# One pool of eight PSUM banks for every tile of a gated cross-attention and expert layer

## The edit

The groups `sc` and `hb` are gone and all eight banks are `jb0` to `jb7`. The table of digits now also names the bank of each `S`, of the first `P` of a group (the other three accumulate in the same bank), of `TO`, `Y` and the column sums. Waits change with it: instead of the wait for the exponential three score tiles back, for the heads of the group before, or for the split of the transposed tile before, TensorE waits for whatever was last put on record as the holder of that bank. The order tables of every stage and engine are new. The matrix products, the activations and the transfers are the same in number and size.

```diff
 ORDER = {
...
     "PE": [
-        "1M12 1M13 ~OP1 ~OPb1 1M14 V3 Vb3 ~OPc1 1M15 ~OPd1 Vc3 Vd3 ~RT0 ~RT1 0P2 1MT 2M0 2M1 2M2 0P3 ~RL0 3K 2M3 3Kb 3Kc 3Kd",
...
+        "~OP1 ~OPb1 V3 1M12 1M13 Vb3 1M14 ~OPc1 1M15 ~OPd1 Vc3 Vd3 2M0 2M1 2M2 ~RT0 ~RT1 0P2 1MT 2M3 3K ~RL0 0P3 2M4 2M5 3Kb",
...
 CLOSING = {
...
     "PE": [
-        "~OP3 ~OP1 ~OPb1 ~OP0 ~OPb0 ~OPc0 ~OPc1 ~OPd0 ~OPd1 ~OP2 ~OPb3 TO0 ~RT0 ~RT1 ~OPb2 ~OPc2 ~OPc3 TO1 ~OPd2 ~OPd3 ~RL0",
-        "TO2 ~RT2 Y0 TO3 ~RT3 Y1 Y2 ~RC0 ~RL1 TO4 Y3 TO5 Y4 TO6 Y5 TO7 Y6 TO8 Y7 TO9 Y8 TO10 ~RC1 ~LI0 Y9 TO11 Y10 ~LI1 TO12",
...
-        "TO25 Y24 TO26 Y25 TO27 Y26 TO28 Y27 TO29 Y28 TO30 Y29 TO31 Y30 TO32 Y31 TO33 Y32 TO34 Y33 TO35 Y34 TO36 Y35 TO37",
...
+        "~OP2 ~OP0 ~OPb0 ~OP1 ~OPb1 ~OPc0 ~OPc1 ~OP3 ~OPb3 ~OPd0 ~OPb2 ~OPd1 ~OPc2 TO0 ~RT0 ~RT1 ~OPd2 ~OPc3 ~OPd3 ~RT2 ~RL0",
+        "TO1 TO2 ~RT3 Y0 TO3 ~RC0 TO4 Y1 Y2 TO5 Y3 Y4 TO6 Y5 TO7 ~RL1 TO8 Y6 TO9 Y7 Y8 ~RC1 TO10 TO11 ~LI0 Y9 Y10 Y11 ~LI1",
...
+        "TO25 TO26 Y24 Y25 TO27 TO28 Y26 TO29 Y27 Y28 TO30 TO31 Y29 Y30 TO32 TO33 Y31 Y32 TO34 Y33 TO35 TO36 Y34 Y35 TO37",
...
 BANK_TABLE = [
-    "012301230130130130132013013233232132103203",
...
+    "012345670123457123457123457134536053605365401625431546712541",
...
 ]
 
-NJB, NSC = 4, 3
-THROUGH_JB = {"M", "MT", "V", "Q", "K", "OP", "T", "RT", "RL", "RC", "LI", "SA", "SB"}
-SAME_BANK = {"ME": "M", "RS": "RL", "PC": "SA", "PD": "SB", "Qb": "Q", "Qc": "Q", "Qd": "Q", "Kb": "K", "Kc": "K", "Kd": "K",
+NJB = 8
+THROUGH_JB = {"CS", "S", "P", "TO", "Y", "M", "MT", "V", "Q", "K", "OP", "T", "RT", "RL", "RC", "LI", "SA", "SB"}
+SAME_BANK = {"E": "S", "NM": "P", "NL": "P", "HI": "TO", "LO": "TO", "FI": "Y", "ME": "M", "RS": "RL", "PC": "SA", "PD": "SB", "Qb": "Q", "Qc": "Q", "Qd": "Q", "Kb": "K", "Kc": "K", "Kd": "K",
              "Vb": "V", "Vc": "V", "Vd": "V", "OPb": "OP", "OPc": "OP", "OPd": "OP"}
 STEPS = {f"{k}{p}": (k, i) for k in ("Q", "K", "V", "OP") for i, p in enumerate(("", "b", "c", "d"))}
 UNBOUND = {"W", "H", "EB", "PA", "SA", "PC", "PB", "SB", "PD", "GA", "NE", "TO", "HI", "LO", "Y", "FI", "SE"}
@@ -212,13 +219,24 @@
         yield (kind, t, NG * t + group, n) if (b >= B - 1 if kind in UNBOUND else kind in START or 0 <= t < B) else None
 
 
+def first_of(item):
+
+    return item[0] != "P" or item[3] == 0
+
+
+def bank_of(kind, t, g, n):
+
+    kind = SAME_BANK.get(kind, kind)
+    return BANKS.get((kind, t, g, 0 if kind == "P" else n))
+
+
 def banks():
 
     found = {}
     for (b, table), digits in zip(bodies(), BANK_TABLE):
         turn = 0
         for (_, _, kind, _), item in zip(tokens_of(table, "PE"), items_of(table, "PE", b)):
-            if kind in THROUGH_JB and item is not None:
+            if kind in THROUGH_JB and item is not None and first_of(item):
                 found[item] = int(digits[turn]) if turn < len(digits) else turn % NJB
                 turn += 1
     return found
@@ -231,7 +249,7 @@
 
     for item in items_of(table, engine, b):
         if item is not None:
-            yield *item, BANKS.get((SAME_BANK.get(item[0], item[0]), *item[1:]))
+            yield *item, bank_of(*item)
 
 
 def loads():
@@ -393,8 +411,6 @@
         def over_tiles(ap):
             return ap.unsqueeze(1).broadcast_to([P, 2, E])
 
-        scs = [ps(f"sc{i}", [P, S]) for i in range(NSC)]
-        hb = ps("hb", [P, S])
         jbs = [ps(f"jb{i}", [P, S]) for i in range(NJB)]
 
         s = {n: sem(n) for n in (
@@ -548,19 +564,21 @@
                     kt, h = n // HG, n % HG
                     if n == 0:
                         pe.wait_ge(s["max_rows_in"], 32 * (g + 1))
-                    wait(pe, s["exp_done"], 16 * g + n + 1 - NSC)
+                    jb_free(j)
                     nc.tensor.matmul(
-                        scs[(16 * g + n) % NSC][:], k_stack[g % 2][0:MAXROW + 2, h * S + kt * P:h * S + (kt + 1) * P],
+                        jbs[j][:], k_stack[g % 2][0:MAXROW + 2, h * S + kt * P:h * S + (kt + 1) * P],
                         q_stack[g % 2][0:MAXROW + 2, h * S:(h + 1) * S], start=True, stop=True).then_inc(s["st_done"], 1)
+                    jb_held(j, s["exp_done"], 16 * g + n + 1)
                 elif kind == "P":
                     if n == 0:
-                        wait(pe, s["nm_done"], g)
+                        jb_free(j)
+                        jb_held(j, s["nm_done"], g + 1)
                         pe.wait_ge(s["rw_done"], 2)
                     pe.wait_ge(s["v_done"], NT * t + n + 1)
                     wait(pe, s["exp_done"], 16 * g + HG * (n + 1))
                     for h in range(HG):
                         last = nc.tensor.matmul(
-                            hb[h * HD:(h + 1) * HD, :], values[:, n, (HG * c + h) * HD:(HG * c + h + 1) * HD],
+                            jbs[j][h * HD:(h + 1) * HD, :], values[:, n, (HG * c + h) * HD:(HG * c + h + 1) * HD],
                             probs[:, n % 2, h, :], start=(n == 0), stop=(n == NT - 1))
                     last.then_inc(s["pv_done"], 1)
                 elif kind == "M":
@@ -612,9 +630,11 @@
                     pe.wait_ge(s["p_const"], 10)
                     pe.wait_ge(s["d_const"], 1)
                     pe.wait_ge(s["c_in1"], 16)
+                    jb_free(j)
+                    jb_held(j, s["rw_done"], 2)
                     for h in range(HG):
                         for k in range(NF):
-                            last = nc.tensor.matmul(hb[h * HD:(h + 1) * HD, 0:E], ones[:], rwc[:, k, :],
+                            last = nc.tensor.matmul(jbs[j][h * HD:(h + 1) * HD, 0:E], ones[:], rwc[:, k, :],
                                                     start=(k == 0), stop=(k == NF - 1))
                     last.then_inc(s["cs_mm"], 1)
                 elif what == "OP":
@@ -691,26 +711,25 @@
                     last.then_inc(s["src_mm"], 1)
                     jb_held(j, s["plan_ready"], 1)
                 elif kind == "TO":
-                    if n == 0:
-                        wait(pe, s["nm_done"], NG * B)
                     pe.wait_ge(s["xe"], n + 1)
-                    wait(pe, s["lo"], n)
+                    jb_free(j)
+                    jb_held(j, s["lo"], n + 1)
                     for k in range(NF):
-                        last = nc.tensor.transpose(hb[:, k * P:(k + 1) * P], xe[n % 2][:, k * P:(k + 1) * P], ident[:])
+                        last = nc.tensor.transpose(jbs[j][:, k * P:(k + 1) * P], xe[n % 2][:, k * P:(k + 1) * P], ident[:])
                     last.then_inc(s["tp"], 1)
                 elif kind == "Y":
                     if n == 0:
                         pe.wait_ge(s["early_ready"], 1)
                         expert[0] = nc.tensor.value_load(expert_of(0), min_val=0, max_val=E - 1)
-                        wait(pe, s["exp_done"], 16 * NG * B)
                         pe.wait_ge(s["ew_in"], 32 * E)
                     pe.wait_ge(s["hi"], n + 1)
                     pe.wait_ge(s["lo"], n + 1)
-                    wait(pe, s["y1"], n + 1 - NSC)
+                    jb_free(j)
+                    jb_held(j, s["y1"], n + 1)
                     e = expert[0]
                     for k in range(NF):
                         for m, (a, w) in enumerate(((xt_hi, e_hi), (xt_lo, e_hi), (xt_hi, e_lo))):
-                            last = nc.tensor.matmul(scs[n % NSC][:], a[n % WORK][:, k, :],
+                            last = nc.tensor.matmul(jbs[j][:], a[n % WORK][:, k, :],
                                                     w[:, bass.ds(e, 1), k, :].rearrange("p a d -> p (a d)"),
                                                     start=(k == 0 and m == 0), stop=(k == NF - 1 and m == 2))
                         if k == 0 and n + 1 < TILES:
@@ -732,13 +751,13 @@
                     act.wait_ge(s["st_done"], 16 * g + n + 1)
                     wait(act, s["w_lo_done"], 2 * NF)
                     wait(act, s["pv_done"], NT * g + kt - 1)
-                    nc.scalar.activation(probs[:, kt % 2, h, :], scs[(16 * g + n) % NSC][:], ACT.Exp)\
+                    nc.scalar.activation(probs[:, kt % 2, h, :], jbs[j][:], ACT.Exp)\
                         .then_inc(s["exp_done"], 1)
                 elif kind == "NM":
                     act.wait_ge(s["pv_done"], NT * (g + 1))
                     if g >= NHEADS:
                         wait(act, s["op_mm"], NT * ((g - NHEADS) // NG + 1))
-                    nc.scalar.activation(heads_hi[:, g % NHEADS, :], hb[:], ACT.Identity,
+                    nc.scalar.activation(heads_hi[:, g % NHEADS, :], jbs[j][:], ACT.Identity,
                                          bias=bias[:, 2, c:c + 1]).then_inc(s["nm_hi"], 1)
                 elif kind == "ME":
                     act.wait_ge(s["mx_done"], 16 * g + n + 1)
@@ -811,7 +830,7 @@
                     act.wait_ge(s["tp"], n + 1)
                     wait(act, s["op_mm"], NT * (B - 1) + min(n + 1, NT))
                     wait(act, s["y"], n + 1 - WORK)
```

(66 more changed lines are left out.)

## The program it belongs to

```python
# B, S, D = 8, 512, 512; 16 heads of 32; 8 experts
def attention(q_in, ctx, Wq, bq, Wk, bk, Wv, bv, Wo, bo):
    Q, K, V = (heads(a @ W.T + b) for a, W, b in ((q_in, Wq, bq), (ctx, Wk, bk), (ctx, Wv, bv)))
    scores = einsum('bhqd,bhkd->bhqk', Q, K) / sqrt(32)
    out = einsum('bhqk,bhkd->bhqd', softmax(scores), V)
    return merged(out) @ Wo.T + bo

def experts(x, router_w, router_b, expert_w, expert_b):       # x: 4096 tokens x 512
    probs = softmax(x @ router_w + router_b)                  # over 8 experts
    e = argmax(probs)                                         # one expert for a token
    return max(probs)[:, None] * (x @ expert_w[e] + expert_b[e])

x = x + tanh(g_xattn) * attention(layernorm(x), ctx, ...)
x = x + tanh(g_ffn) * experts(layernorm(x), ...)
```

## Baseline

| What | Value |
| --- | --- |
| median of the runs | 1068.54 us |
| profiled execution, its own time | 1065.83 us |
| its span | 1064.1 us |
| TensorE (PE) busy | 986.8 us, 93% |
| ScalarE (ACT) busy | 805.0 us, 76% |
| VectorE (DVE) busy | 724.2 us, 68% |
| GpSimd (POOL) busy | 358.2 us, 34% |
| mean granted TensorE clock | 0.977 of full speed |
| PE's share of the chain that ended last | 64% |

### One profiled run, no edit

The page is one execution under the profiler, slowest core; times in us unless marked ns, Lnnn a source line. Parts: engine busy times, 40 slices in busy tenths (PEclk is TensorE's granted clock), DMA queues, the critical chain, the costliest instruction groups (busy, mean ns, idle before and its releaser), DMA issues.

```text
span 1064.1 us, 18849 instructions
## 1 busy us (share of the span) xinstructions
PE 986.8 (93%) x5208; PEld 644.6 (61%) x5208; DVE 724.2 (68%) x1647; ACT 805.0 (76%) x1905; POOL 358.2 (34%) x476
## 2 busy tenths in 40 slices
PE   4898999999999999999999999999999897979895
PEld 3564556656665676567656665666566445757674
DVE  6646645885687578766876687568766773767564
ACT  4679868898799889988998899789988893323331
POOL 6044520553055206520562056004201004244545
PEclk9899989999999999999999999999999999989998
DMA  6464433544454446444544455244324688334432
GB/s 208 120 189 130 136 113 91 169 138 132 117 174 135 137 110 177 129 140 111 173 141 133 122 160 157 68 119 136 91 64 113 232 326 311 126 117 161 144 106 94
DMA packets 76645, 152.94 MB, mean 144 GB/s; under 512 B 19518, under 2 KB 20542, under 8 KB 74368
## 3 DMA queue, kind: packets, MB, share of 16 engines
q1 hardware_dynamic: 62048, 107.09, 34.6%
q0 software_dynamic: 13920, 43.85, 12.8%
q10 hardware_dynamic: 576, 0.79, 0.3%
HBM read 67.20 MB, written 35.44 MB: 96 GB/s over the span
## 4 chain that ended last, share of the span: by engine, by line
PE 64%; ACT 11%; DMA 7%; issue 6%; DVE 6%; POOL 3%; SPq 2%; DVEq 1%; another core or an unknown queue 0%; ACTq 0%; POOLq 0%
PE jb L529 10%; PE jb L572 10%; PE jb L531 10%; PE jb L530 10%; PE sc L552 9%; PE hb L562 9%; ACT jb L747 6%; ACT probs L735 3%; PE sc L713 3%; DVE maxima L844 2%; DMA tiles_room<-rows,max_rows 2%; DMA k_stack<-k_hi 2%; SPq L448 1%; DMA q_stack<-q_lo 1%; POOL out_x L1163 1%
## 5 line engine op out<-in xcount | busy, mean ns | idle before, releaser
L844 DVE TENSOR_REDUCE maxima<-jb 128x1 f32<-128x512 f32 x512 | 333.8, 686 | 153.4 <-PE jb L572 149.5
L747 ACT ACTIVATE jb<-jb,maxima 128x512 f32<-128x512 f32 x512 | 339.7, 669 | 64.0 <-DVE maxima L844 60.6
L735 ACT ACTIVATE probs<-sc 128x512 f32<-128x512 f32 x512 | 280.2, 607 | 16.5 <-PE sc L552 15.7
L572 PE MATMUL jb<-k_stack,q_stack 96*128 96x512 f32 x512 | 202.2, 437 | 23.8 <-ACT jb L747 7.4
L552 PE MATMUL sc<-q_stack,k_stack 98*128 98x512 f32 x512 | 189.8, 425 | 4.6 <-ACT probs L735 3.8
L572 PEld LDWEIGHTS jb<-k_stack,q_stack 96*128 96x128 f32 x512 | 95.9, 193 | 104.9 <-issue 40.2
L552 PEld LDWEIGHTS sc<-q_stack,k_stack 98*128 98x128 f32 x512 | 93.3, 190 | 84.9 <-ACT probs L735 37.0
L562 PE MATMUL hb<-probs,values 128*32 128x512 f32 x1024 | 137.1, 614 | 1.1
L1117 POOL TENSOR_TENSOR row<-rt,tiny 128x2 f32<-128x2 f32 x15 | 10.8, 719 | 297.2 <-DVE rt L922 297.2
L747 ACT ACTIVATION_READ_ACCUMULATOR jb<-jb,maxima 128x1 f32 x512 | 107.3, 209 | 0.0
L814 ACT ACTIVATE heads_hi<-hb 128x512 fp32r<-128x512 f32 x39 | 23.3, 596 | 81.6 <-PE hb L699 62.7
(11 more groups left out here) (242 smaller groups left out, 1779.1 us busy)
## 6 DMA issues: line engine op xcount, KB each, us to landing
q_stack<-q_hi SPq DMA_DIRECT2D x256, 64.0 KB, 2.0
k_stack<-k_hi SPq DMA_DIRECT2D x248, 64.0 KB, 2.0
stage<-in_x SPq DMA_DIRECT2D x59, 256.0 KB, 3.1
q_stack<-q_lo SPq DMA_DIRECT2D x128, 64.0 KB, 2.0
late_room<-in_ew POOLq DMA_DIRECT2D x32, 256.0 KB, 3.3
ew_hi<-late_room POOLq DMA_DIRECT2D x32, 256.0 KB, 3.2
ew_lo<-late_room POOLq DMA_DIRECT2D x32, 256.0 KB, 4.0
e_lo<-ew_lo SPq DMA_DIRECT2D x8, 1024.0 KB
```

The lines of the kernel that those rows point to most:

```text
L572: nc.tensor.matmul(jbs[j][:], q_stack[g % 2][0:MAXROW, n * P:(n + 1) * P], k_stack[g % 2][0:MAXROW, h * S:(h + 1) * S], start=True, stop=T ...
L735: nc.scalar.activation(probs[:, kt % 2, h, :], scs[(16 * g + n) % NSC][:], ACT.Exp)\
L747: nc.scalar.activation(jbs[j][:], jbs[j][:], ACT.Exp, bias=maxima[g % 2][:, n:n + 1], accum_out=row_sums[g % 2][:, n:n + 1]).then_inc(s["m ...
L844: nc.vector.tensor_reduce(maxima[g % 2][:, n:n + 1], jbs[j][:], AX.X, ALU.max, negate=True)\
```

## Measured

The kernel now needs 3.3% less time.

The kernel after took 1030.88 us (median of four runs, 1028.29 to 1035.74) against 1068.39 us before (median of four, one of them an outlier of 1850.7 us): 0.9668 of the time, with a 95% interval of 0.9635 to 0.9701. That is 37.5 us less. The profiled execution took 1035.74 us, the slowest of the four, with a span of 1034.0 us, so the two spans differ by 30.1 us only. Its granted clock was 0.977, as in the profile before; the other three had 0.981 to 0.983.

The account below looks back on a forecast made before the run. The prediction took TensorE to bound the kernel where most time goes; 3 us from steady batches, 3 from opening and last batch, 4 from closing, perhaps 0 to 4 by clock, were summed to some 9 us: 1060 us, range 1047 to 1073.

Parts of the forecast that it names:

- A steady batch can give back at most its 1.8 us of idle time, and the steady batches together about 3 us: Steady batches: TensorE is busy 103.17 of 105.00 us, so banks return at most 1.8 us each, about 3 us in all.
- Waits for banks come to 23.0 us, of which less than half will come back: TensorE's bank waits: 7.4 us maximum tiles, 3.8 us exponentials, 11.8 us transposed expert tile; less than half of 23.0 us returns.
- About 4 us from the closing stage: Closing stage: TensorE is idle 18.6 of 119.00 us, of which freer banks give back about 4 us.
- a bank's wait partly turns into another wait: Opening and last batch: ScalarE is busy 94.70 of 113.00 and 86.80 of 103.00 us, so bank waits partly become engine waits.
- About 3 us from the opening and the last batch: Opening and last batch: TensorE is idle 10.1 and 6.7 us, of which about 3 us comes back.
- Filled gaps might bring 0 to 4 us by the clock: Opening and closing stretches, granted clock 0.86 and 0.94: filling some gaps might give 0 to 4 us more.
- The sum: Whole kernel: the terms for steady batches, opening and last batch, and closing stage make some 9 us, or 1060 us.
- The new order tables, not the banks, may decide: Order tables put late transfers before ready work: some 1.5 us lost eight times, about 1080 us; slower by over 2%: 0.06.

## Review

### Why the prediction was wrong

**The cause.** The gain comes from new order tables together with a common pool of banks. With the old order on the pool the kernel took 1063.4 us, 0.5% under before; with the new table for the steady batches on the pool it took 1042.7 us, 2.5% under; with all new tables 1030.9 us, 3.3% under. With the same new steady table and the old division of the banks it took 1262.7 us, 18% over. So the pool alone is worth little, and this order needs the pool. Whether an order remade for the old division would also gain was not tried.

**A steady batch can give back at most its 1.8 us of idle time, and the steady batches together about 3 us.** This is the step that failed. Six steady batches gave back 15.8 us, 2.6 us each. The visible idle time fell by 3.2 us, about what the forecast allowed; the other 12.4 us came out of TensorE's busy time, 617.5 us before and 605.1 us after for the same work at a granted clock of 1.00. Matmuls start 0.23 us apart but are drawn 0.40 us long, so by these figures a wait of up to some 0.16 us leaves no idle time in the profile, and the sum took such waits for work. The distance from start to start shows such waits: it was 290 ns on average behind a transposed score tile before and 273 ns after, 292 and 280 ns behind a maximum tile, against 233 ns between projections that wait for nothing. It does not tell which of the short waits were for a bank. These two kinds make up some 11 us of the gain, and another 6 us is in small matmuls (transposes, router), 38.7 us before and 32.7 us after; value products and projections nearly cancel. The small ones moved with the order: they took 38.2 us with the old order on the pool and 33.1 us with the new steady table.

**Waits for banks come to 23.0 us, of which less than half will come back.** The waits named did go, from 7.4 to 1.0 us at the maximum tiles, from 3.8 to 0.5 us at the scores, and the 11.8 us at the transposed expert tiles entirely. Most of that is not the gain: the 11.8 us at the expert tiles turned into other waits, and the larger waits stood at the weight loads, which were idle 37.0 us waiting for exponentials and 27.5 us for maximum tiles before, 14.8 and 5.7 us after. That idle time is no price either: with the old order on the pool these two fell to 14.2 and 20.8 us, and the kernel was 0.5% faster only.

**About 4 us from the closing stage.** In the profiled runs it became 2.4 us longer. With more banks the transposes no longer waited for the split of the tile before, and waited for their input instead, 18.0 us against 6.4 us; behind that stand the rows gathered from memory. That a bank's wait partly turns into another wait was foreseen. How much this stage gave apart from that stays open: its granted clock was 0.93 after and 0.96 before, and it took 169.9 us with all new tables on seven banks against 183.2 us on eight, so more than banks moves it.

**About 3 us from the opening and the last batch.** This term was too small as well: up to the first output projection the profiled run was 10.3 us shorter and in the last stretch 6.6 us, 16.9 us together. They have to be taken together, as the new tables moved 21 matmuls from the second into the first. Part of it is the clock, below. In the start, from 35 us on, the distance behind maximum tiles fell from 456 to 348 ns on average, and from 395 to 332 ns outside the stretches at the lower of TensorE's two levels (1.2 and 2.4 GHz).

**Filled gaps might bring 0 to 4 us by the clock.** Over the whole span nothing came back in the profiled pair, 0.977 in both; within it the clock moved. In start and last stretch together the granted clocks (0.91 and 1.00 before, 0.96 and 0.96 after) make some 30 us at the lower level before and some 19 us after, which is worth up to some 5 of the 16.9 us, an estimate: projections start 0.43 us apart at that level against 0.23 us. The closing stage lost about as much. Whether the new tables moved the clock or chance did, no run separates.

**The sum.** The terms 3, 3 and 4 us with 0 to 4 us for the clock make 10 to 14 us, and not some 9 us; that would have been about 1055 to 1059 us, still far above the 1030.9 us measured. In the profiled pair the same terms measured 15.6, 16.9 and -2.4 us, together 30.1 us.

**The new order tables, not the banks, may decide.** It was named as the way to a slower kernel, 1080 us. The tables did decide, and in the other direction. After, projections, maximum tiles and the rest of the shared kinds held five banks or more 31% of a steady batch, which the old four could not do, while the scores held three or more 18% of it instead of 29%. With three banks kept for the scores the kernel with the new steady table took 1240.4 us. With one kept for the value products it took 1048.8 us; that bank had been held 92% of the time anyway.

### What to carry to other kernels

When buffers are pooled, remake the order of the work too, and judge the two together: each alone may look useless or harmful. Look for TensorE's short waits in the distance from start to start of its matmuls, and at its weight loads, not in its busy share; the same work at the same clock with less busy time is the sign that waits hid there. The Trainium skill (Perfetto Trace Analysis, "Matmuls") advises that independent matmul groups rotate through different banks so that the emptying of one overlaps the next; this kernel did so before and after, and what mattered beyond it was which kinds of tiles could borrow from each other, 1042.7 us against 1240.4 us with the same order.

### What was not expected of the hardware

The eighth bank was held together with all the others only 9% of the steady time, and still taking it away, with the banks dealt out anew, made the kernel 4.5% longer than with eight (1077.5 against 1030.9 us, measured beside kernels before of 1064.8 and 1068.4 us) and slower than before. The share of time in which a resource is full said little here of what it is worth. A likely reason, which no run isolates, is that the order of TensorE's work is fixed by a table, so that one late tile holds up all that stand behind it.

With the new steady order on the divided banks TensorE was busy 678.6 of 799.1 us, while 605.1 us did for the same stretch after. Most of these 73.5 us are waits that look like work. Not all of them: the granted clock was 0.97 in this stretch against 1.00, which makes some 48 us at the lower level, worth up to 24 us of busy time by an estimate from these two shares.
